# An attention-and-gate block on eight cores: second x_hat moves to VectorE, POOL's memsets are held back, and all orders are laid out anew

**Trace summary.** The page is one execution under the profiler, slowest core; times in us unless marked ns, Lnnn a source line. Parts: engine busy times, 40 slices in busy tenths (PEclk is TensorE's granted clock), DMA queues, the critical chain, the costliest instruction groups (busy, mean ns, idle before and its releaser), DMA issues.

```text
span 103.8 us, 3031 instructions; the slowest of 8 cores (101.3 to 103.8 us)
## 1 busy us (share of the span) xinstructions
PE 88.6 (85%) x1140; PEld 48.9 (47%) x1140; DVE 72.4 (70%) x138; ACT 65.1 (63%) x126; POOL 49.5 (48%) x102
## 2 busy tenths in 40 slices
PE   4990389999799977698999999979999999999920
PEld 3770143342443855466354453424536466567920
DVE  5499787163799999759899989887596614003890
ACT  0570604597536425459689798968987999985400
POOL 7899606518007708024537355382653747262040
PEclk9999955799999999859999999999999999999995
DMA  0891000213424332231212213300000000000006
GB/s 22 210 265 35 0 0 0 70 42 90 103 58 96 81 82 58 52 89 40 57 28 71 66 28 81 78 4 9 0 2 7 0 9 1 0 6 0 0 14 189
DMA packets 8013, 5.30 MB, mean 51 GB/s; under 512 B 2112, under 2 KB 7744, under 8 KB 8000
## 3 DMA queue, kind: packets, MB, share of 16 engines
q1 hardware_dynamic: 6752, 4.26, 17.4%
q10 hardware_dynamic: 1248, 0.85, 3.0%
HBM read 1.38 MB, written 0.52 MB: 18 GB/s over the span
## 4 chain that ended last, share of the span: by engine, by line
SPq 34%; PE 34%; DVE 12%; issue 8%; DMA 7%; ACT 2%
SPq L264 23%; PE banks L703 11%; SPq L274 10%; PE banks L679 7%; PE banks L571 4%; PE banks L594 4%; DMA x_nat<-in_x 4%; DVE x_hat L480 3%; PE banks L607 3%; PE banks L613 3%; DVE rowmax L492 2%; DVE var_e L474 2%; DMA stack<-parts 2%; PE banks L652 2%; DMA stack<-mT_sb 2%
## 5 line engine op out<-in xcount | busy, mean ns | idle before, releaser
L492 DVE TENSOR_REDUCE rowmax<-banks 128x2 f32<-128x1024 f32 (+3 forms) x64 | 44.4, 747 | 6.3 <-PE banks L660 6.1
L389 ACT ACTIVATE probs<-banks 128x512 f32<-128x512 f32 x80 | 41.6, 612 | 9.7 <-PE banks L679 9.5
L339 POOL TENSOR_SCALAR_AFFINE_SELECT probs<-probs 128x256 f32<-128x256 f32 (+1 forms) x56 | 23.8, 439 | 25.4 <-ACT probs L389 25.3
L703 PE MATMUL banks<-probs,v_cols 128*32 128x256 f32 (+3 forms) x288 | 21.8, 410 | 0.4 <-issue 0.3
L679 PE MATMUL banks<-stack 64*64 64x512 bf16 (+3 forms) x256 | 19.0, 312 | 2.6 <-DMA stack<-mT_sb 2.5
L652 PE MATMUL banks<-stack 64*64 64x512 bf16 (+7 forms) x256 | 16.2, 300 | 1.5 <-DVE rowmax L492 0.7
L327 POOL TENSOR_TENSOR hT<-hT,gate_s 128x512 f32<-128x512 f32 x6 | 7.5, 1267 | 13.2 <-ACT hT L369 13.2
L679 PEld LDWEIGHTS banks<-stack 64*64 64x64 bf16 x256 | 7.6, 108 | 11.7 <-ACT probs L389 6.3
L652 PEld LDWEIGHTS banks<-stack 64*64 64x64 bf16 x256 | 7.3, 108 | 11.3 <-DVE rowmax L492 5.6
L660 PE MATMUL banks<-diag,ident_b 64*64 64x128 bf16 (+1 forms) x160 | 10.6, 210 | 0.0
L703 PEld LDWEIGHTS banks<-probs,v_cols 128*32 128x32 f32 x288 | 6.9, 108 | 6.5 <-issue 3.6
(11 more groups left out here) (74 smaller groups left out, 90.3 us busy)
## 6 DMA issues: line engine op xcount, KB each, us to landing
stack<-parts SPq DMA_DIRECT2D x48, 64.0 KB, 2.0
stack<-mT_sb SPq DMA_DIRECT2D x32, 2.0 KB
x_nat<-in_x SPq DMA_DIRECT2D x1, 256.0 KB, 6.3
y<-y_sb SPq DMA_DIRECT2D x1, 256.0 KB, 2.4
y<-y_sb SPq DMA_DIRECT2D x2, 128.0 KB, 2.3
wg_int<-in_wg ACTq DMA_DIRECT2D x1, 192.0 KB, 5.0
wu_int<-in_wu ACTq DMA_DIRECT2D x1, 192.0 KB, 6.5
wd_int<-in_wd ACTq DMA_DIRECT2D x1, 192.0 KB, 6.3
```

The source lines that it names most:

```text
L339: nc.gpsimd.affine_select(out=part, in_=part, compare_op=ALU.is_ge, fill=0.0, base=0, pattern=[[0, part.shape[1]], [1, 128]], channel_mult ...
L389: nc.scalar.activation(probs[n % 2][:, i, :], bank[BANK["key", m][0]], ACT.Exp, scale=float(E) ** -0.5).then_inc(exp_done, 1)
L492: last = nc.vector.tensor_reduce(rowmax[:, n % 2, :, group], psum[:, first:first + 2, col:col + width], AXIS_X, ALU.max)
L703: last = mm(dst[32 * c:32 * c + 32, a:z], v_cols[b][:, j, f, sub, c, :], probs[n % 2][:, 2 * r + side, col:col + z - a], start=sub == 0 an ...
```

**Starting point.**

| what | before |
|---|---|
| time, median of 3 runs | 106.9 us (lowest 106.07) |
| profiled execution: its time | 105.48 us |
| its span, slowest core | 103.8 us (cores 101.3 to 103.8) |
| busy PE / DVE / ACT / POOL | 88.6 / 72.4 / 65.1 / 49.5 us |
| granted TensorE clock, 5 to 10 / 10 to 15 / 15 to 20 / 20 to 25 us | 1.00 / 0.76 / 0.56 / 1.00 |
| PE busy in 40 to 50 / 70 to 80 / 80 to 90 us | 8.00 / 9.78 / 9.99 us |
| chain that ended last, by engine | SPq 34%; PE 34%; DVE 12%; issue 8%; DMA 7%; ACT 2% |
| VectorE's statistics of two 128x128 tiles (L468) | 0.48 us |
| last max DMA landed, on the chain | 69.76 us |

**Reference program.**

```python
def reference(x, Wq, Wk, Wv, Wout, w_gate, w_up, w_down):   # x: (16, 512, 128) f32
    xn = layernorm(x)                                        # no affine part, eps 1e-5
    q, k, v = (einsum('bld,dhe->blhe', xn, W) for W in (Wq, Wk, Wv))   # 16 heads of 8
    a = einsum('bqhd,bkhd->bhqk', q, k) / 8 ** 0.5
    a = softmax(where(tril, a, NEG_INF))
    s = einsum('bhqk,bkhd->bqhd', a, v) . Wout
    g = silu(((silu(xn . wg.T) * (xn . wu.T)) . wd.T))       # int32 weights, scaled by 1/127; hidden 384
    return x + s * g
```

**Patch.** POOL's list of work (from its first named memset on) waits for all four tiles of the first x_hat. The second batch's x_hat and the last addition of batch 0 go from POOL to VectorE. The first norm computes var + eps inside a Newton step and no longer by an operation of its own. SyncE issues the loads of wv, wd and wout in place of ScalarE. A spread waits for each flag only the first time. And all five orders are new; among others `down1` and `g1` move from the end towards the middle.

```diff
@@ -54,47 +54,44 @@
 LAST_ATTENDS = (N_A * (N_Q - 1) + 2, N_A * N_Q)
 
 
-STEPS_0 = 4 + 3
-STEPS_1 = STEPS_0 + 4 + 3 * NEWTON
-
 
 
 PE_TEXT = """
-xT0.0@4 xT0.1@5 qk0.0@6 qk0.1@7 gate0.0@4 gate0.1@5 gate0.2@4 xT1.0@6 up0.0@5 xT1.1@7 up0.1@0 qk1.0@4 qk1.1@6
-gate1.0@7 row@01 row@23 gate1.1@5 gate1.2@4 row@01 row@23 up0.2@6 up1.0@7 row@01 up1.1@5 row@23 row@01 v0@4 v1@6
-row@23 row@01 up1.2@7 down0.0@5 row@23 down0.1 row@01 row@23 key@4 key@6 key@7 down0.2 row@01 key@4 key@6 key@7
-row@23 key@4 down0.3 row@01 key@6 pair@74 row@23 at@6 row@01 key@7 key@4 row@23 at key@7 key@4 row@01 at key@7
-row@23 key@4 at key@7 row@01 key@4 row@23 key@7 key@5 key@4 at row@01 key@7 key@5 key@4 row@23 at row@01 pair@75
-key@4 at at row@23 row@01 key@7 pair@54 at@6 row@23 key@7 key@5 key@4 at at row@01 key@7 key@5 row@23 at key@4
-key@7 row@01 key@5 row@23 key@4 key@7 at key@5 key@4 key@7 row@01 row@23 key@5 key@4 at key@7 key@5 key@4 row@01
-at key@7 at key@5 key@4 row@01 row@23 key@7 key@6 at@5 at key@4 pair@76 row@01 row@23 at at pair@47 key@6 row@01
-at key@4 key@7 key@2 key@6 key@3 pair@01 at at at pair@47 pair@62 on@3 on@0 down1.0@1 at@43 oT@7 key@6 key@5
-key@0 key@2 at at at pair@76 pair@50 down1.1 at pair@76 on@5 down1.2 at at at on@7 down1.3 on@6 oT@5 out@4 oT@7
-out@5 out@6
+xT0.0@4 xT0.1@5 qk0.0@6 qk0.1@7 gate0.0@4 gate0.1@5 gate0.2@4 v0@6 xT1.0@5 xT1.1@4 up0.0@0 up0.1@7 qk1.0@4
+qk1.1@6 gate1.0@5 gate1.1@7 gate1.2@4 row@01 row@23 up0.2@6 up1.0@5 row@01 up1.1@7 row@23 down0.0@4 row@01
+down0.1 row@23 row@01 down0.2 up1.2@6 row@23 down0.3 row@01 v1@5 row@23 down1.0@7 row@01 down1.1 key@6 key@4
+key@5 row@23 row@01 key@6 down1.2 pair@45 key@6 row@23 down1.3 key@4 key@5 key@6 row@01 row@23 at@4 key@5 key@6
+row@01 row@23 key@5 at key@7 pair@65 at row@01 key@7 at key@6 key@5 row@23 key@7 row@01 key@6 row@23 key@5 key@7
+at row@01 key@6 pair@57 row@23 at at row@01 pair@65 at key@7 row@23 key@6 row@01 at@4 key@5 key@7 key@6 row@23
+at key@5 key@7 row@01 key@6 row@23 key@5 at key@7 key@6 row@01 key@5 row@23 at key@7 key@6 key@5 row@01 at key@7
+key@6 key@5 row@23 at pair@76 row@01 key@5 row@23 key@7 at at key@6 key@5 row@01 key@7 key@4 row@23 key@6 key@5
+row@01 key@7 at@4 at key@6 pair@57 row@01 at at key@6 key@2 key@5 key@3 pair@01 at at at pair@76 pair@52 at
+at@01 on@7 key@6 key@5 key@3 key@2 at at at pair@47 pair@65 key@3 key@2 at on@4 on@7 at at at oT@6 on@5 on@4
+out@7 oT@6 oT@5 out@4 out@6
 """
 ACT_TEXT = """
-xT0 gu wd hi0.0 hi0.1 wo gate0.0 gate0.1 mid0.0 mid0.1 gate0.2 xT1 up0.0 up0.1 hi1.0 hi1.1 mid1.0 gate1.0 mid1.1
-gate1.1 gate1.2 up0.2 up1.0 up1.1 v0 v1 up1.2 exp exp exp exp exp exp exp down0 exp exp exp exp exp exp exp exp
-exp exp exp exp exp exp exp exp exp exp exp exp ev exp exp exp exp exp exp exp exp exp exp exp exp exp exp exp
-exp exp exp exp exp exp exp ev exp exp exp exp exp exp exp exp exp exp exp exp exp exp exp exp exp exp exp exp
-exp ev oT exp exp exp exp exp exp exp exp exp exp ev ev down1 oT oT
+xT0 gu hi0.0 wd hi0.1 wo gate0.0 gate0.1 gate0.2 mid0.0 v0 xT1 mid0.1 up0.0 up0.1 hi1.0 hi1.1 mid1.0 gate1.0
+gate1.1 mid1.1 gate1.2 up0.2 up1.0 up1.1 up1.2 down0 v1 exp exp exp exp exp exp exp exp exp exp down1 exp exp
+exp exp exp exp exp exp exp exp exp exp exp exp exp exp exp ev exp exp exp exp exp exp exp exp exp exp exp exp
+exp exp exp exp exp exp exp exp exp exp exp ev exp exp exp exp exp exp exp exp exp exp exp exp exp exp exp exp
+exp exp exp exp ev exp exp exp exp exp exp exp exp exp exp ev ev oT oT oT
 """
 DVE_TEXT = """
-hat0.0 hat0.1 hat0.2 hat0.3 xT0 stat newt res0.0 res0.1 lo0.0 lo0.1 xT1 res1.0 res1.1 row row lo1.0 row row row
-split0 row row flip0 row row row lo1.1 row row flip1 row row row row flip2 row row row row g0 row flip3 row row
-row row row flip4 row row row row row flip5 row row row row flip6 row row row row row flip7 on on on on on g1
-out out add1 out add2
+hat0.0 hat0.1 hat0.2 hat0.3 xT0 stat newt res0.0 hat1.0 hat1.1 hat1.2 hat1.3 res0.1 lo0.0 xT1 lo0.1 res1.0
+res1.1 lo1.0 lo1.1 row row row row row split0 row row flip0 row row g0 row row flip1 row row row row row flip2
+g1 row row row row row row flip3 row row row row row flip4 row row row row row flip5 row row row row flip6 row
+row row row flip7 on on on on on out add0 out out add1 add2
 """
 POOL_TEXT = """
-vset ones zero hat1.0 hat1.1 hat1.2 hat1.3 h0.0 h0.1 h0.2 h1.0 h1.1 h1.2 split1 mask mask mask mask split2 mask
-mask mask mask split3 mask mask mask mask split4 mask mask mask mask mask split5 mask mask mask mask mask mask
-split6 mask mask mask mask mask mask split7 mask mask mask mask mask mask mask mask mask mask mask add
+ones zero vset h0.0 h0.1 h0.2 h1.0 h1.1 h1.2 split1 mask mask mask split2 mask mask mask mask mask split3 mask
+mask mask mask mask split4 mask mask mask mask mask split5 mask mask mask mask mask split6 mask mask mask mask
+mask split7 mask mask mask mask mask mask mask mask mask mask mask mask
 """
 SP_TEXT = """
-hh0.0 hh0.1 hh0.2 mh0.0 hm0.0 mm0.0 lh0.0 hl0.0 lh0.1 mm0.1 hm0.1 hl0.1 mh0.1 mh0.2 lh0.2 hm0.2 mm0.2 hl0.2
-hh0.3 mh0.3 hm0.3 mm0.3 lh0.3 hl0.3 hh1.0 mh1.0 max lh1.0 hm1.0 mm1.0 hl1.0 hh1.1 lh1.1 mm1.1 max hl1.1 mh1.1
-hm1.1 max lh1.2 mm1.2 hl1.2 mh1.2 hm1.2 hh1.2 max hh1.3 mm1.3 hl1.3 mh1.3 hm1.3 lh1.3 max max max max store
-store store
+hh0.0 hh0.1 hh0.2 hh0.3 mh0.0 mh0.1 lh0.0 lh0.1 mm0.0 hl0.0 hm0.0 hl0.1 hm0.1 mm0.1 mm0.2 hl0.2 hm0.2 mh0.2
+lh0.2 mm0.3 lh0.3 hl0.3 mh0.3 hm0.3 mh1.0 hm1.0 lh1.0 hh1.0 mm1.0 hl1.0 max hm1.1 mh1.1 hh1.1 lh1.1 mm1.1 hl1.1
+max hh1.2 lh1.2 hl1.2 mm1.2 mh1.2 max hm1.2 hh1.3 lh1.3 mm1.3 hl1.3 hm1.3 mh1.3 max max max max max store store
+store
 """
 
 
@@ -252,13 +249,23 @@
             sp.dma_start(x_nat[0][:, 0:T // 2, :], tokens(x, 0)[:, 0:T // 2, :]).then_inc(xb_in, 16)
             sp.dma_start(wqk_sb[:, :, :], wqk[:, :, :]).then_inc(w_qk, 16)
             sp.dma_start(x_nat[1][:, :, :], tokens(x, 1)).then_inc(x1_in, 16)
+            sp.dma_start(wv_sb[:, :], wv[:, :]).then_inc(w_v, 16)
+            sp.dma_start(wd_int[:, :, :], wd.rearrange("(c p) d -> p c d", p=128)).then_inc(w_d, 16)
+            sp.dma_start(wo_nat[:, :], wout[:, :]).then_inc(w_o, 16)
+
+            begun = []
 
             def spread(pair, b, g):
                 i, j = ("hml".index(part) for part in pair)
-                sp.wait_ge(q_set[b], 1)
-                sp.wait_ge(k_set[b], 1)
-                sp.wait_ge((hi_out, mid_out, lo_done)[i], 2 * b + 1)
-                sp.wait_ge((hi_out, mid_out, lo_done)[j], 2 * b + 2)
+
+                if b not in begun:
+                    begun.append(b)
+                    sp.wait_ge(q_set[b], 1)
+                    sp.wait_ge(k_set[b], 1)
+                for side, part in ((0, i), (1, j)):
+                    if (b, side, part) not in begun:
+                        begun.append((b, side, part))
+                        sp.wait_ge((hi_out, mid_out, lo_done)[part], 2 * b + 1 + side)
                 src = bass.AP(parts[b], 32 * g * parts_pitch + i * L, [[parts_pitch, 32], [(3 + j - i) * L, 2], [1, L]])
                 dst = bass.AP(stack[b], PAIRS.index(pair) * pitch + 4 * g * L, [[8 * pitch, 16], [L, 4], [1, L]])
                 sp.dma_start(dst, src).then_inc(stack_in[b][g], 16)
@@ -340,6 +347,7 @@
                                             pattern=[[0, part.shape[1]], [1, 128]],
                                             channel_multiplier=-1).then_inc(masked, 1)
 
+            pool.wait_ge(xhat[0], T)
             for name in POOL_ORDER:
                 if name[0] == "zero":
                     nc.gpsimd.memset(blocks_of(1, 0), 0.0).then_inc(q_set[1], 1)
@@ -347,21 +355,12 @@
                     nc.gpsimd.memset(blocks_of(1, 1), MINUS_ONES).then_inc(k_set[1], 1)
                 elif name[0] == "vset":
                     v_constants()
-                elif name[0] == "hat":
-                    b, t = name[1:]
-                    pool.wait_ge(ln_step, STEPS_1)
-                    nc.gpsimd.tensor_scalar(x_hat[b][:, t, :], x_nat[b][:, t, :], moments[b][:, t, 0:1],
-                                            rstd[b][:, t:t + 1], ALU.subtract, ALU.mult).then_inc(xhat[b], 1)
                 elif name[0] == "h":
                     hidden(*name[1:])
                 elif name[0] == "split":
                     split_max(nc.gpsimd, pool, name[1])
                 elif name[0] == "mask":
                     mask(*divmod(name[1], UNITS // 2))
-                elif name[0] == "add":
-                    pool.wait_ge(sg_done, 1)
-                    nc.gpsimd.tensor_tensor(y_sb[0][:, :], y_sb[0][:, :], x_nat[0][:, :, :].rearrange("p t d -> p (t d)"),
-                                            ALU.add).then_inc(y_done[0], 1)
 
         @block.scalar
         def _(act):
@@ -371,9 +370,6 @@
             act.dma_start(x_nat[0][:, T // 2:T, :], tokens(x, 0)[:, T // 2:T, :]).then_inc(xa_in, 16)
             act.dma_start(wg_int[:, :], wg[:, :]).then_inc(w_gu, 16)
```

(11 more changed lines are left out.)

**Forecast.** It saw one chain bounding the kernel until about 70 us (x_hat, q and k, bf16 parts, SyncE's spreads, VectorE's maxima), then a nearly full TensorE; 4.2 + 1.5 + 1 = 6.7 us saved gave 100.2 us, between 96.5 and 104.3.

**Effect.** New time over old: 0.935, so faster.

The changed kernel takes 100.37 us (median of four runs, 99.14 to 101.08); the kernel before, beside it, 106.55 us (median of four, one of which took 158.14). The ratio of the undisturbed runs is 0.935, with a 95% interval of 0.923 to 0.948: faster, by 6.2 us of the medians and 6.9 us by the ratio.

What follows compares the result with a forecast made beforehand.

Steps and rivals of the forecast that it cites:

- x_hat 4.4 us sooner: Front: with memsets held back, x_hat saves 2.3 us, var_e leaving the path 1.9, the shorter Newton step 0.2.
- 0.25 were estimated: First x_hat on VectorE: 0.25 us a tile without memsets beside it, from the statistics' 0.48 us for two tiles.
- The clock, counted at 1.8 us: Batch 0's q and k: TensorE barely pauses after warm-up, the clock stays up, 1.95 us in place of 3.75.
- the spreads start some 4 us earlier: SyncE's spreads, after the front: they were to start some 4 us earlier.
- 2 us were counted for the norm and its x_hat together: VectorE's front: delayed memsets meet the second norm and its x_hat, ahead of part of batch 0's splitting; 2 us taken back.
- Cheaper spreads: SyncE's queue: dropping most waits frees about 0.1 us for each of 48, 4.8 us; with VectorE's maxima almost as full, 1.5 counted.
- Moving the second down product: TensorE's full tail: moving the second down product out of it gives about 1 us.
- 4.2 for the front: Front's share of the forecast sum: x_hat 4.4 us sooner and the clock's 1.8, with 2 us taken back for delayed memsets.

**Why the prediction was right, and where its steps were not.**

The prediction was 100.2 us; the kernel takes 100.37 us. Its main cause was right; the size of several terms was not, and that the sum came so near is luck.

**The main cause is POOL's memsets waiting for the first x_hat: 3.6 us, more than half of the gain.** That one line, put into the kernel before by itself, took it to a ratio of 0.966 (102.06 and 102.56 us); taken out of the changed kernel, it cost 3.8 to 4.4 us, by means or by ratios (102.98 to 103.63 us). The prediction had x_hat 4.4 us sooner, and it was 4.5 (12.1 to 7.6 us, median of the cores); a free tile took 0.28 us where 0.25 were estimated, and in the changed kernel without the wait four of them took 5.86 us. Before, the first row maxima were transposed at 35.2 us, but SyncE had spreads to issue ahead of them until 37.7; with the wait alone it is through at 34.0 and sends them at 34.8 in place of 37.8 (medians of the cores). The Trainium skill, "SBUF — State Buffer", section "SBUF: two separate sides", says that VectorE's two-port operations and POOL share one pair of ports under an exclusive lock, held for the whole instruction, and the loser blocks. The trace agrees that VectorE blocks; here an operation that had lost did not always get its turn at the end of one memset when the next followed at once. In the kernel before, the tiny var_e started at 5.77 us within the first of two v_cols memsets of 1.81 us and ended at 8.03, with the second.

**The clock, counted at 1.8 us, stayed up for q and k as said, but on five of the eight cores it only fell later.** q and k of batch 0 took 1.95 us, not 3.75, with the granted clock at 1.00 from 5 to 15 us, where it had been 0.76 and 0.56 in the two stretches from 10 to 20 us. TensorE had been idle for 2.70 us after its warm-up; now x_hat arrives before the warm-up ends. The fall came after that: the changed kernel's busy time by stretch (core 5; columns: length, then busy us and counts of PE, PEld, DVE, ACT, POOL, then clock, DMA share, GB/s):

```profile
5.00:10.00 5.00, 4.37 (x28) 3.08 (x26) 3.87 (x22) 3.10 (x7) 2.17 (x2) 1.00 0.48 130
10.00:15.00 5.00, 3.39 (x8) 1.06 (x6) 4.62 (x12) 3.38 (x7) 4.94 (x4) 1.00 0.22 51
15.00:20.00 5.00, 4.28 (x16) 3.45 (x17) 4.00 (x9) 2.32 (x6) 0.30 (x4) 0.66 0.22 52
```

Before the fall TensorE had waited 2.33 us for VectorE's first residual; then it ran at 0.50, half clock, from 15.5 to 19 us, which makes the 0.66, and the eight v products took 2.08 us. Cores 1 and 6 waited 2.33 us too, kept 1.00, and took 1.16 us for them; why their clock stayed up is open. The fall cost some 1.5 us: the first row maximum starts at 25.5 to 26.0 us on the five cores with it (0, 2, 3, 5 and 7) and at 23.9 to 24.6 us on the three without. With the held-back memsets alone the clock fell on all eight cores, to 0.66 to 0.83 over the 10 us from 15 to 25 us, as low as before in those from 10 to 20 us; so those 3.6 us are not the clock's. The Trainium skill, "TensorE: Matmul & The Clock Gate", section "Part 1: The HAM clock gate (the "warmup" mystery)", has two levels, 1.2 and 2.4 GHz, set by how busy TensorE has been. The trace agrees on the two levels, 0.50 and 1.00, and in that both falls followed a wait; the cores that kept 1.00 show that the length of the wait alone does not decide.

**The step that failed is "the spreads start some 4 us earlier".** The very first spread does, by 6.2 us (17.6 to 11.5 us), but the first row maximum starts at 25.6 us in both kernels. Three things took the gain. The clock's later fall is one. The memsets blocked the second norm for 2.95 us beyond the 0.17 us of each of its two operations, where 2 us were counted for the norm and its x_hat together. And the new orders do other work first: with the old orders and all the new code the first maximum came at 23.3 us.

**Cheaper spreads were sized at 1.5 us; on top of the wait alone they are worth some 0.3 us, which two runs cannot tell from nothing, and with the rest of the new code and the old orders 3.3 us.** Added to the wait alone they left it at 101.79 and 102.28 us. All the code without them took 102.94 us, with them 99.6 (both with the old orders). With x_hat on POOL the first maxima come at 34.6 us and the queue, through with its spreads at 34.0, waits for VectorE; speeding it up to 32.4 changes nothing. With x_hat on VectorE the maxima come at 33.1 us, but the four tiles stand ahead of part of batch 0's splitting, and the queue is through at 35.7 only; cheaper spreads bring that to 33.3. So only both together move the time. That it is the x_hat among the rest of the code (the weights' issue, the shorter Newton step, the last addition) is read from the chains, where POOL's x_hat stood with up to 3.98 us and VectorE's with 1.10; it was not run by itself. In the changed kernel, with its new orders, putting the waits back cost some 1.6 us by the spans, near the 1.5 counted; its one comparable time is 100.68 us.

**Moving the second down product was to give 1 us out of the tail.** It was not run by itself. On top of the new code, the new orders as a whole give nothing that the times can measure: 99.6 us (99.36 to 100.11) without them, 100.37 (99.14 to 101.08) with them, the ratios to the kernel before 0.941 and 0.935 with intervals that overlap. They come 1.3 us later to the first exponential and make that up behind it. They are not worthless as such: with the spreads' four waits put back, the old orders took 102.43 to 103.02 us and the new ones 100.68, with median core spans of 99.9 to 100.9 against 98.2 to 99.1 us. New orders and cheaper spreads in part save the same time. So the sum 4.2 for the front, 1.5 for the spreads and 1 for the down product was near by compensation: added up one change after the other, the runs give about 3.6 for the wait, 2.7 for x_hat and spreads together, and 0 for the orders on top.

**What to carry to other kernels.**

Look at what a fill on POOL runs beside: a memset that nobody waits for yet can hold up a tiny VectorE operation on the critical path for the length of several memsets, and one semaphore wait moves it. Where two engines feed one hand-over, as VectorE and an in-order DMA queue do here, speeding up either alone may show nothing; test the pair before throwing either away. A new order of all work should be measured against the old order with the new code, or it gets the credit of the code; and an order that shows nothing there may still have been worth something with the old code.

**What the runs showed that was not expected.**

A VectorE operation can be passed over by memset after memset. On POOL the next one started some 0.07 us before the one ahead had ended (6.21 us against 4.47 + 1.81), and in the changed kernel without the wait one 128x128 x_hat tile took 5.28 us across three of them, where a free one takes 0.28. It is not always so: in the changed kernel var_e, begun at 9.84 us in a memset that had started at 9.57, ended at 11.40 with it, though the next began at 11.32. What decides it stays open. The operations of the Newton steps went on at 0.16 us beside the same memsets. Four semaphore waits that are already met cost SyncE about 0.08 to 0.10 us a DMA, and with 48 spreads in one in-order queue that was enough to decide when the first maxima were sent, once VectorE was early.
